# Token rows scattered straight into expert slots, and loaded as one block per expert

**Profile.** How to read it: one execution, slowest core, us unless ns; L and a number is a source line. 1 busy time by engine, 2 the same in 40 slices (tenths; PEclk the granted TensorE clock), 3 DMA queues, 4 the chain that set the end, 5 groups by cost and what they waited for, 6 DMA issues and landing times.

```text
span 1678.1 us, 29622 instructions
## 1 busy us (share of the span) xinstructions
PE 1406.9 (84%) x9056; PEld 1255.2 (75%) x9056; DVE 1048.8 (62%) x2172; ACT 907.2 (54%) x1767; POOL 708.6 (42%) x761
## 2 busy tenths in 40 slices
PE   5988877612787888888829999999999999999997
PEld 4776666511676666766619999998999999899996
DVE  5555555551566566665547677676767767677665
ACT  6554444311455555555416666666666666666663
POOL 2034444455766666666355234152523415242010
PEclk9998888755999999999959999999999999999998
DMA  2000000012556566566521010010101001010000
GB/s 99 7 8 7 7 6 6 7 21 36 186 188 199 183 196 207 188 200 189 186 73 38 2 35 23 15 44 13 41 3 31 25 13 44 13 38 7 7 1 7
DMA packets 67671, 108.95 MB, mean 65 GB/s; under 512 B 27205, under 2 KB 46469, under 8 KB 67488
## 3 DMA queue, kind: packets, MB, share of 16 engines
q1 hardware_dynamic: 44224, 74.24, 13.6%
q0 software_dynamic: 22528, 33.72, 7.4%
q10 hardware_dynamic: 864, 0.29, 0.1%
HBM read 86.97 MB, written 37.95 MB: 74 GB/s over the span
## 4 chain that ended last, share of the span: by engine, by line
PE 56%; issue 18%; POOL 12%; DVE 5%; DMA 4%; ACT 3%; POOLq 1%; another core or an unknown queue 1%; DVEq 0%; ACTq 0%; SPq 0%
PE bank L834 15%; PE bank L839 7%; POOL experts L497 7%; PE bank L884 6%; PE bank L823 5%; POOL slot_ids L439 4%; PE bank L869 3%; PE bank L859 3%; DMA experts<-xhat_rows,experts 3%; PE bank L754 3%; PE bank L925 3%; PE bank L742 2%; ACT layer_r L1034 2%; PE bank L870 2%; PE bank L860 2%
## 5 line engine op out<-in xcount | busy, mean ns | idle before, releaser
L834 PE MATMUL bank<-layer_r 128*128 128x256 f32 x2048 | 309.7, 289 | 11.1 <-issue 5.1
L497 POOL DMA_INDIRECT experts<-xhat_rows,experts x256 | 268.4, 1048 | 119.8 <-issue 88.0
L1328 DVE TENSOR_TENSOR layer_r<-W,layer_r 128x1024 fp32r<-128x1024 f32 (+2 forms) x229 | 256.4, 1121 | 58.3 <-ACT layer_r L1166 57.7
L834 PEld LDWEIGHTS bank<-layer_r 128*128 128x128 f32 x2048 | 267.8, 192 | 16.1 <-issue 13.0
L559 POOL TENSOR_TENSOR layer<-layer 128x256 f32<-128x256 f32 x120 | 87.3, 728 | 422.5 <-ACT layer L1241 422.1
L1166 ACT ACTIVATE layer_r<-W 128x1024 fp32r<-128x1024 f32 (+2 forms) x226 | 221.8, 982 | 56.9 <-PE bank L884 36.3
L754 PE MATMUL bank<-experts_r 128*96 128x512 f32 x768 | 210.7, 427 | 0.0
L532 POOL DMA_INDIRECT layer<-y_rows,layer x128 | 170.4, 1331 | 38.2 <-issue 29.4
L742 PE MATMUL bank<-ident,experts 128*128 128x128 f32 x512 | 78.0, 302 | 124.3 <-DMA experts<-xhat_rows,experts 113.8
L839 PE MATMUL bank<-layer_r 128*128 128x256 f32 x1024 | 175.7, 284 | 0.0
L754 PEld LDWEIGHTS bank<-experts_r 128*96 128x96 f32 x768 | 132.2, 177 | 51.3 <-issue 1.4
(11 more groups left out here) (140 smaller groups left out, 2680.5 us busy)
## 6 DMA issues: line engine op xcount, KB each, us to landing
y_rows<-experts SPq DMA_DIRECT2D x64, 512.0 KB
W<-in_w SPq DMA_DIRECT2D x32, 416.0 KB
experts<-in_moe_in SPq DMA_DIRECT2D x64, 192.0 KB
experts<-in_moe_down SPq DMA_DIRECT2D x64, 96.0 KB
experts<-xhat_rows,experts POOLq DMA_INDIRECT x256
xhat_rows<-W SPq DMA_DIRECT2D x8, 256.0 KB
slot_ids<-W POOLq DMA_INDIRECT x128
layer<-y_rows,layer POOLq DMA_INDIRECT x128, 3.6
```

The source lines that it names most:

```text
L497: pool.indirect_dma_start(xg[s][:, c, :], None, xhat_rows, bass.IndirectOffsetOnAxis(ap=idx[s][:, c:c + 1].bitcast(U32), axis=0), bounds_c ...
L834: pe.matmul(out, Whi1[s][:, c * step + at:c * step + at + P], x_[:, c, :], start=(n == 0 and c == 0 and x_ is hi), stop=False, skip_group_ ...
L1328: return nc.vector.tensor_tensor(dst, src, hi.bitcast(F32), ALU.subtract)
```

**Starting point.**

| what | before |
|---|---|
| median time, unprofiled | 1613.29 us |
| span of the profiled execution | 1678.1 us |
| busy: PE, PEld, DVE, ACT, POOL | 1406.9, 1255.2, 1048.8, 907.2, 708.6 us |
| window 100 to 200 us: PE busy, granted clock, DMA share | 81.88 us, 0.88, 0.03 |
| window 600 to 650 us: PE busy, granted clock, DMA share, rate | 42.78 us, 0.93, 0.63, 200 GB/s |
| the id scatters, 128 of them | 128.1 us on POOL, 106.4 to 390.2 us |
| the row gathers, 256 of them | 268.4 us on POOL, mean 1048 ns |
| fill of slot_ids, 2 transfers of 64 KB | issued at 11.8 us |

**Task.**

```python
x = x + attention0(layernorm(x))
x = x + moe(layernorm(x))            # the change
x = x + attention1(layernorm(x))
x = x + ffn1(layernorm(x))

def moe(x):                          # C = 2 * N * TOP_K // E = 512
    scores, idx = top_k(softmax(x @ gate_w.T), TOP_K)
    pos = arange(P) - starts[e_sorted]        # place of the pair in its expert
    valid = pos < C
    xbuf = zeros((E, C, D)).at[e_sorted, pos].set(x[tok_sorted], mode='drop')
    y = silu(xbuf @ w_gate.T) * (xbuf @ w_up.T) @ w_down.T     # per expert
    y_pair = y[e_sorted, min(pos, C - 1)] * (s_sorted * valid)[:, None]
    return zeros((N, D)).at[tok_sorted].add(y_pair)
```

**Patch.** The arrays slot_ids and xhat_rows are no longer used. The normalized rows are scattered to y_rows at their slots, and each expert reads its 512 rows of y_rows in one transfer and later stores its results over them. All of y_rows is set to zero first, by 16 transfers of 2 MB from a zeroed tile (D1, which later holds a decay table). xh2 and the slot lists have four buffers. The loops over batches of the first stage are unrolled.

```diff
+SENDS = 4
+ROW_FILLS = E * CAP * D // (P * H1 * SEQ)
-        xh2 = take([TB, D])
+        xh2 = [take([TB, D]) for _ in range(SENDS)]
...
 (SP)
-            sp.wait_ge(S["no_id_ready"], 1)
-            ...fill slot_ids; store_xhat(b) for each b...
-            sp.wait_ge(S["a_scat"], NB)
-            sp.wait_ge(S["decay1_ready"], 4)
-            sp.wait_ge(S["a_stored"], 16 * NB)
+            sp.wait_ge(S["zeros_ready"], 1)
+            n = H1 * SEQ // D
+            rows_of = y_rows.rearrange("(a p n) d -> a p (n d)", p=P, n=n)
+            for a in range(ROW_FILLS):
+                sp.dma_start(rows_of[a], D1[:].rearrange("p a b -> p (a b)")).then_inc(S["rows_cleared"], 16)
+            sp.wait_ge(S["a_prob"], NB * 3 * NG)
...
+            def load_rows(e, s):
+                if not isinstance(e, int) or e >= B2:
+                    sp.wait_ge(S["b_x_ps"], e - 1)
+                sp.dma_start(xg[s], y_rows[bass.ds(e * CAP, CAP), :].rearrange("(p c) d -> p c d", c=CT)
+                             ).then_inc(b_rows[s], 16)
-            def expert_step(e, s, more_weights=True):
-                if more_weights:
+            def expert_step(e, s, more=True, rows=True):
+                if rows:
+                    load_rows(e + 3, 1 - s)
+                if more:
                     load_expert(e + 2, s)
                 store_expert(e - 1, 1 - s)
             for s in range(2):
                 load_expert(s, s)
-            sp.wait_ge(S["a_ids"], 16 * NB * TB * TOPK)
-            load_ids(0, FIRST_IDS, "b_first_ids")
-            load_ids(FIRST_IDS, E, "b_all_ids")
+            all_sent(sp)
+            for e in range(4):
+                load_rows(e, e % 2)
             load_expert(2, 0)
...
 (POOL)
+            pool.memset(D1[:], 0.0).then_inc(S["zeros_ready"], 1)
...
                 pool.indirect_dma_start(
-                    slot_ids, bass.IndirectOffsetOnAxis(ap=scat[own(b)][:, c:c + 1].bitcast(U32), axis=0),
-                    tok[own(b)][:, c // TOPK:c // TOPK + 1], None, bounds_check=E * CAP - 1, oob_is_err=False,
-                ).then_inc(S["a_ids"], 16)
+                    y_rows, bass.IndirectOffsetOnAxis(ap=scat[b % SENDS][:, c:c + 1].bitcast(U32), axis=0),
+                    xh2[b % SENDS][:, c // TOPK, :], None, bounds_check=E * CAP - 1, oob_is_err=False,
+                ).then_inc(a_sent[b % SENDS], 16)
...
             turn(1, True, True, False)
-            pool.wait_ge(S["small_loaded"], 16 * NSMALL)
-            pool.wait_ge(S["table_filled"], 16 * (E * CAP // (P * no_id.shape[1])))
-            turn(2, True, True, True)
-            with pool.Fori(3, LASTB - 1) as b:
+            pool.wait_ge(S["rows_cleared"], 16 * ROW_FILLS)
+            for b in range(2, LASTB - 1):
                 turn(b, True, True, True)
...
-            pool.wait_ge(S["b_first_ids"], 16)
-            ...gather(e, s): copy of the ids, four indirect loads from xhat_rows, for each expert...
 (PE)
-                pe.wait_ge(b_rows[s], (e - s) * 32 + 64)
+                pe.wait_ge(b_rows[s], (e - s) * 8 + 16)
 (DVE)
-            scale_rows(lambda t: x1[:, t, :], xh2, mv2, rstd2, b, "a_rstd2",
-                       (("a_x2T_ps", b), ("a_stored", 16 * b)), "a_xh2")
+            if b >= SENDS:
+                dve.wait_ge(a_sent[b % SENDS], SENT * (b // SENDS))
+            scale_rows(lambda t: x1[:, t, :], xh2[b % SENDS], mv2, rstd2, b, "a_rstd2", (), "a_xh2")
...
 (ACT)
+            act.wait_ge(S["rows_cleared"], 16 * ROW_FILLS)
             decay(1, D1, "decay1_exp", range(H1))
```

More of the change, by code:

```diff
@@ L40 @@
 LAYER1_R_WORDS = 4 * DC * 512 + 4 * DC * SEQ + 4 * SEQ
-EXPERT_WORDS = 2 * (DC * 2 * FE + D) + (E + 2) * CT + 4 * CT * D + 2 * CAP
+EXPERT_WORDS = 2 * (DC * 2 * FE + D) + 4 * CT * D + 2 * CAP
 EXPERT_R_WORDS = 4 * (DC * 2 * FE + D) + 4 * DC * CAP + 4 * CAP
@@ L115, in build @@
         one = sb("one", [P, 1])
-        tokens = sb("tokens", [P, T // P], I32)
         slope = sb("slope", [P, H0 + H1])
@@ L221, in build @@
         wsum = take([TB * TOPK])
-        scat = [take([TB * TOPK], I32) for _ in range(2)]
-        tok = [take([TB], I32) for _ in range(2)]
-        no_id = take([CAP * E // P // 2])
+        scat = [take([TB * TOPK], I32) for _ in range(SENDS)]
         take, take_r = stage(("experts", EXPERT_WORDS, F32), ("experts_r", EXPERT_R_WORDS, F32R))
@@ L231, in build @@
         Whi, Wlo = ([take_r([WE + D], F32R) for _ in range(2)] for _ in range(2))
-        all_ids = take([E, CT], I32)
-        idx = [take([CT], I32) for _ in range(2)]
         xg = [take([CT, D]) for _ in range(2)]
@@ L264, in build @@
         NAMES = """
-        x_first x_loaded ident_loaded consts_loaded small_loaded w0_loaded w0o_loaded norm_loaded table_filled no_id_ready xg_cleared nslope_ready decay0_exp
+        x_first x_loaded ident_loaded consts_loaded small_loaded w0_loaded w0o_loaded norm_loaded nslope_ready decay0_exp
         decay1_exp decay0_ready decay1_ready bf_ready cleared cleared_v half_ready
@@ L269, in build @@
         a_out_ps a_x1 a_xh2 a_x2T_ps a_x2T a_log_ps a_logit a_ln_steps a_var a_rstd a_ln2_steps a_var2 a_rstd2
-        a_sel_steps a_ntop a_exp a_selb a_rank_ps a_pos_steps a_slot_steps a_scat a_tok a_ids a_stored a_x1sum
-        b_first_ids b_all_ids b_idx b_x_ps b_xhi b_xlo b_whi b_wlo b_dhi b_dlo
+        a_sel_steps a_ntop a_exp a_selb a_rank_ps a_pos_steps a_slot_steps a_scat a_x1sum zeros_ready rows_cleared
+        b_x_ps b_xhi b_xlo b_whi b_wlo b_dhi b_dlo
         b_gu_ps b_silu b_h b_hhi b_hlo b_y_ps b_ya b_yb
@@ L283, in build @@
         b_stored = [sem(f"b_stored{i}") for i in range(2)]
+        a_sent = [sem(f"a_sent{i}") for i in range(SENDS)]
         d_row = [sem(f"d_row{i}") for i in range(TB * TOPK)]
@@ L325, in after, with all_sent @@
                 eng.wait_ge(S[name], value)
-        NSMALL = 6
+        NSMALL = 5
         B2 = 2
-        FIRST_IDS = 4
         LASTB = NB - 1
+        SENT = 16 * TB * TOPK
+        def all_sent(eng):
+            for i in range(SENDS):
+                eng.wait_ge(a_sent[i], SENT * (NB // SENDS))
         block = ctx.enter_context(nc.Block())
@@ L346, in _ @@
             sp.dma_start(X[:, TB:, :], x[:, TB:, :]).then_inc(S["x_loaded"], 16)
-            sp.wait_ge(S["no_id_ready"], 1)
[L350 to L361, removed]
-            sp.wait_ge(S["a_scat"], NB)
-            sp.wait_ge(S["decay1_ready"], 4)
-            sp.wait_ge(S["a_stored"], 16 * NB)
-            def load_ids(first, last, loaded):
-                sp.dma_start(all_ids[:, first:last, :], slot_ids[first * CAP:last * CAP, :].rearrange(
-                    "(e p c) o -> p e (c o)", p=P, c=CT)).then_inc(S[loaded], 16)
+            sp.wait_ge(S["zeros_ready"], 1)
[4 more added lines that the diff above has]
+            sp.wait_ge(S["a_prob"], NB * 3 * NG)
             def load_expert(e, s):
@@ L408, in _ @@
                 expert_step(i * 2 + 2, 0)
-            expert_step(E - 3, 1)
+            expert_step(E - 3, 1, rows=False)
             load_layer1(E // B2 - 2)
-            expert_step(E - 2, 0, more_weights=False)
+            expert_step(E - 2, 0, more=False, rows=False)
             load_layer1(E // B2 - 1)
-            expert_step(E - 1, 1, more_weights=False)
+            expert_step(E - 1, 1, more=False, rows=False)
             store_expert(E - 1, 1)
@@ L423, in _ @@
             sp.wait_ge(S["d_stored"], 16 * NB)
-        def own(b):
-            return 1 if isinstance(b, int) and b == LASTB else 0
         def a_scatter(pool, b, pairs=range(TB * TOPK)):
             if pairs[0] == 0:
-                if not own(b):
-                    after(pool, "a_ids", b * (16 * TB * TOPK))
                 pool.wait_ge(S["a_scat"], b + 1)
-                pool.tensor_copy(tok[own(b)], tokens[:, bass.ds(b * TB, TB)]).then_inc(S["a_tok"], 1)
-                pool.wait_ge(S["a_tok"], b + 1)
                 pool.sem_inc(S["pool_carrier"], 1)
@@ L452, in _ @@
             pool.memset(half[:], -0.5).then_inc(S["half_ready"], 1)
-            pool.memset(no_id, 1.0).then_inc(S["no_id_ready"], 1)
+            pool.memset(D1[:], 0.0).then_inc(S["zeros_ready"], 1)
             pool.wait_ge(S["half_ready"], 1)
@@ L481, in _ @@
             a_scatter(pool, LASTB)
-            pool.wait_ge(S["a_stored"], 16 * NB)
             pool.wait_ge(S["a_slot_steps"], NB * SLOT_STEPS)
[L487 to L500, removed]
-            pool.wait_ge(S["b_first_ids"], 16)
[L503 to L509, removed]
             for s in range(2):
@@ L666, in a_back2 @@
                 after(pe, "a_xlo", b + 3 if not isinstance(b, int) or b < LASTB - 1 else NB)
-                transpose4(bank[0], xh2).then_inc(S["a_x2T_ps"], 1)
+                transpose4(bank[0], xh2[b % SENDS]).then_inc(S["a_x2T_ps"], 1)
             def a_logits(b):
@@ L729, in _ @@
             turn(1, True, True, True)
-            with pe.Fori(2, LASTB) as b:
+            for b in range(2, LASTB):
                 turn(b, True, True, True)
```

(17 more changed lines are left out.)

**Outcome.** The edit saved 5.2% of the run time.

| what | before | after |
|---|---|---|
| median time | 1611.48 us (1609.24 to 1613.32) | 1526.8 us (1524.42 to 1529.15) |
| ratio | | 0.9479, 95% interval 0.9463 to 0.9495 |
| span of the traced execution | 1678.1 us, in a second trace 1601.7 us | 1522.5 us |
| mean granted clock in it | 0.924, in the second trace 0.943 | 0.961 |

The change saves about 84.7 us. The trace of before that stands ahead of the prediction was of a disturbed execution: its span is 67 us over the timed runs, and in one later series a single timed run of this kernel took 1674.26 us where the others took 1603 to 1609. Here is the page of the kernel after, in parts: the SP queue (packets, MB, share of 16 engines) and groups of instructions (busy us, mean ns, idle before and what ended it).

The account below looks back on a forecast made before the run. The prediction took the expert stage to be held by TensorE's wait for gathered rows, afterwards by TensorE at 5.3 us or transfers; 55 + 18 - 18 - 2 = 53 us off the span, about 51 off 1613, gave 1562 us, range 1532 to 1602.

Parts of the forecast that it names:

- The expert stage gets faster by 55 us, to 5.6 to 5.8 us an expert: Expert stage: with rows asked for two experts ahead on the SP queue, about 365 us instead of 420.
- the chain of gather issue, landing and transpose: Expert stage before: this chain was mostly the difference between 6.56 us an expert and TensorE's own 5.3.
- an allowance of 0.3 to 0.5 us over TensorE's 5.3: Expert stage: 5.6 to 5.8 us an expert expected, with some collisions, where TensorE alone needs 5.3.
- The new loads move all 512 rows and come close to a limit of transfers, 4.8 us an expert; TensorE alone needs 5.3: Expert stage: 1.56 MB an expert at 325 GB/s gives 4.8 us, close to TensorE's 5.3; either may limit.
- The head of the stage loses 18 us: Start of the expert stage: id load and gathers go, one row load of about 5 us stays; 18 us less.
- The zeroing of 33.5 MB holds the attention stage for 13 to 25 us, say 18: Attention stage: zeroing y_rows ends at 110 to 120 us and GpSimd's rsqrt waits for it; 18 us more.
- The strongest way to the slow side: Attention stage: zeroing at some 180 GB/s loses 100 us instead of 18, near 1640 us; slower overall had 0.08.
- Scatters of 1 KB rows cost GpSimd about as much as those of 4-byte ids: Attention stage scatters: GpSimd's time is the descriptors', as in the gathers, so only 1 or 2 us more.
- Every expected term sums to 55 + 18 - 18 - 2 = 53: Whole kernel: experts and their head save, zeroing and scatters cost; 53 us off the profiled span, about 51 off 1613.

**Why the prediction was wrong.**

The main cause of the measured 84.7 us is that GpSimd no longer gathers the experts' rows. With those gathers put back alone, on the new array and with the same bytes as in the changed kernel, the program took 1589.27 us instead of 1526.8: 62.5 us. The rest, some 22 us, lies for the most part in the attention stage: with the slot lists of the old kernel given four buffers and the copy of the ids taken out, and nothing else but unrolled loops, it took 1587.32 us where the unchanged kernel took 1606.58, 19.3 us less; unrolling alone left it as it was (ratio 0.9983 to 1.0026). The forecast was 1562 us, 1532 to 1602; the time is 1526.8.

- **The expert stage gets faster by 55 us, to 5.6 to 5.8 us an expert: the pace is right, its cause only in part.** It takes 5.68 us an expert, 363.4 us. The gain is 49.1 us, since in an undisturbed trace an expert took 6.45 us before and not 6.56. The forecast put the wait down to the chain of gather issue, landing and transpose. It is narrower: GpSimd's issue by itself set most of the pace. One expert cost it four gathers of 1.0 us, 0.30 us between them, and about 1.1 us for the copy of its ids and the wait behind it, 6.0 to 6.2 us in all; with four row buffers instead of two, which take the round trip out of the path, GpSimd still needed 6.24 us an expert and only 7 us came back (ratio 0.9959, 0.9939 to 0.9979). Part of the gain goes with the clock, of which the forecast said nothing: over the stage the granted clock rose from 0.95 to 0.99. Where it was 1.00 in both traces an expert took 5.65 us instead of 6.08, which accounts for some 28 of the 49 us (an estimate from two windows of 50 us); the other 21 lie where the clock was lower before. With the gathers put back it was 0.92, so it rose with their going; no run separates it. That the pace came out within 5.6 to 5.8 is in part luck: it was an allowance of 0.3 to 0.5 us over TensorE's 5.3, not worked out from a wait. On the issue by GpSimd the Trainium skill says, in "DMA: Bandwidth & Descriptors", section "SWDGE vs HWDGE vs iDMA", that a transfer issued from GpSimd has its descriptors computed by a program on that engine, while SP's are made in hardware. The trace agrees: about 1.0 us of GpSimd for each gather of 128 rows, and none for a block of 512 rows loaded by SP.
- **The new loads move all 512 rows and come close to a limit of transfers, 4.8 us an expert; TensorE alone needs 5.3: in between.** The stage ran at 5.68 us. TensorE was busy for 338.9 of 363 us and waited for rows for only some 1 us after the first expert, but transfers do reach it by another way: ScalarE waited 75.0 us for the experts' weights, whose transfers took 5.1 us from issue to landing, and TensorE waited 19.2 us for the work of VectorE that stands behind them. The DMA share rose from 0.62 to 0.80. Whether the rate or the order of the SP queue delays the weights was not tried.
- **The head of the stage loses 18 us: half of it.** From the last scatter to the first transposes it went from 15.5 to 6.15 us, 9.4 less. The trace that the forecast read was disturbed and had some 28 us there.
- **The zeroing of 33.5 MB holds the attention stage for 13 to 25 us, say 18: this term was mis-sized.** It was 4.3 us. The transfers ran from 11.9 to 99.5 us, 33.5 MB in 87.6 us = 383 GB/s, where the forecast took 325 to 365; and the wait, which was needed from about 95.3 us on, ended at 99.54. With this wait moved behind the rsqrt that hung on it the time was 1523.72 us, no clear change, so there were no 18 us to be had. The strongest way to the slow side, zeroing at 180 GB/s, did not come near.
- **Scatters of 1 KB rows cost GpSimd about as much as those of 4-byte ids: right.** 1013 ns each, where the ids took 1001 and, in the undisturbed trace, 1043.
- **The step that failed: "Every expected term sums to 55 + 18 - 18 - 2 = 53".** These are the experts, the head of their stage, the zeroing and the scatters. The sum had no term for the list buffers, which the diff multiplies, and for the copy, which it takes out of the attention stage. Before, VectorE wrote the next batch's list (the last one's apart) only when the scatters ahead of it had landed, and GpSimd copied the token ids for each batch. GpSimd's scatters end the stage, so holes near its end move that end: 5.43 us idle ahead of the last batch but one, 4.68 us inside the last one (with no releaser named), and 1.1 us a batch. Four lists without the copy moved the last scatter from 333.1 to 311.5 us, 21.6 us; the share of each of the two was not separated. So the stage got 18.7 us shorter, not 20 longer, and that difference of 39 us is more than the whole miss of 35 us. The head gave 9 us less than forecast and the experts 6 us less, which leaves 24; 2 us came behind the expert stage, and the other 9 are not placed by the traces: the forecast started from 1613 us and took 2 us off for tracing, and the undisturbed trace of before is 10 us under the median of its timed runs.

**What to carry to other kernels.**

In this kernel an indirect transfer of 128 rows costs its issuer about 1.0 us, in a few cases up to 2.0, and 0.3 us between two, for rows of 4 bytes and of 1 KB alike. When one engine issues four of them for each step of a stage, add up its own time first; if rows can be put into place once by the scatter, a block load costs that engine nothing. Then look for the next transfer in the chain, here the experts' weights. Read a diff for the buffers that it multiplies and the small copies that it drops: where an engine's queue of work ends a stage, a wait that empties the queue can move the end by all of its length. And compare the span of a trace with the timed runs before taking durations from it: 67 us too much was the sign that one stage in it was not typical.

**What the runs showed of the hardware.**

Zeroing from on-chip memory to HBM, in transfers of 2 MB with 16 KB contiguous for each partition, ran faster than any rate read from the kernel before. Windows of the kernel after (window: busy us and instructions of PE, PEld, DVE, ACT, POOL; granted clock, DMA share, GB/s):

```profile
0.00:50.00 50.00, 28.38 (x125) 24.39 (x126) 31.38 (x47) 27.14 (x59) 12.05 (x11) 0.90 0.92 350
50.00:100.00 50.00, 44.60 (x267) 39.05 (x265) 29.91 (x89) 37.17 (x83) 2.85 (x4) 1.00 0.94 403
```

That is 403 GB/s at a DMA share of 0.94, with the other engines computing beside it. The Trainium skill, "DMA: Bandwidth & Descriptors", section "Where 436 GB/s comes from", puts the ceiling of the ports of on-chip memory at 435 GB/s and says that for transfers with HBM a limit of about 358 GB/s per core, half of a stack's 716 GB/s, binds. Here one core ran, and the measurement is above that second figure and below the first; for this case the measurement decides.

One traced execution of the unchanged kernel (span 1678.1 us) showed 53 us, in five pieces of up to 12.1, in which VectorE waited for nothing that the trace names; another (span 1601.7 us) had none of them. What caused it stays open; unrolling the loops did not change the timed runs.
